# Narrow attentions: scores from 32-row strips of the array, maxima transposed together with the query parts

### What is the reference?

```python
# "first": causal; "last": no mask. H = 16, HD = 8, T = 512
scores = jnp.einsum('bhqd,bhkd->bhqk', q, k) * scale
attn = jax.nn.softmax(scores + mask, axis=-1)
out = jnp.einsum('bhqk,bhkd->bhqd', attn, v)
return out.transpose(0, 2, 1, 3).reshape(b, t, d) @ wo + bo
```

### What was edited?

Both score matmuls contract one head's own rows only: the row scores the 24 rows of its parts, the scores the 32 rows that hold the maxima too. The maxima are written into the two spare columns of the query parts, which are transposed a second time as a whole, 128 columns instead of 8, and copied to a new tile `q_shifted`. `q_alone`, `max_parts`, `max_t`, their memsets and their DMAs are gone; `load_rest`, the load of the later layers' weights, now comes first on the DMA queue of `first`. In the causal layer the two heads' mask matmuls, over all 128 rows, come after both score matmuls.

```diff
-        self.q_alone = sb("q_alone", [P, 2, HEADS, SEQ], BF16)
+        self.q_shifted = sb("q_shifted", [P, 2, GROUPS, SEQ], BF16)
...
         @block.sync
-            (place: 4 DMAs qkt -> q_alone a turn; max: 4 DMAs max_t -> q_alone a group; then load_rest)
+        if causal:
+            def _(sp):
+                core.load_rest(sp)
...
-                if n == 0:
-                    pe.wait_ge(s.q_alone_ready.sem, s.q_alone_ready.at(t, 16 * GH))
+                if n == 0:
+                    stage.after(pe, "parts3")
...
                 for h in range(2):
-                    bank = n % 2 * 2 + h
-                    last = nc.tensor.matmul(PS[:, bank, 0:keys],
-                                            s.q_alone[:, b, GH * g + 2 * half + h, c * P:(c + 1) * P],
-                                            s.qkt[:, b, g, 1, 0:keys], start=True, stop=not causal)
-                    if causal:
-                        last = nc.tensor.matmul(PS[:, bank, keys - P:keys], ident_b[:, :], core.mask[:, :],
+                    first_row = QUAD * (2 * half + h)
+                    rows = slice(first_row, first_row + 3 * HD8)
+                    last = nc.tensor.matmul(PS[:, bank + h, 0:keys], s.qkt[rows, b, g, 0, c * P:(c + 1) * P],
+                                            s.qkt[rows, b, g, 1, 0:keys], start=True, stop=not causal)
+                if causal:
+                    for h in range(2):
+                        last = nc.tensor.matmul(PS[:, bank + h, keys - P:keys], ident_b[:, :], core.mask[:, :],
                                                 start=False, stop=True)
...
                     for c in range(TILES):
-                        last = nc.tensor.transpose(PB[0:2 * GH, STAGE, c * P:(c + 1) * P],
-                                                   s.max_parts[:, g, c, :, :].rearrange("p j r -> p (j r)"),
-                                                   ident_b[:, :])
+                        heads = s.q_parts[:, b, c, GH * g:GH * (g + 1), :]
+                        last = nc.tensor.transpose(PB[:, STAGE, c * P:(c + 1) * P],
+                                                   heads.rearrange("p h r -> p (h r)"), ident_b[:, :])
...
-                    if u == 0:
-                        pe.wait_ge(s.max_placed[g].sem, s.max_placed[g].at(t, 16 * GH))
+                    if u == 0 and g:
+                        stage.after(pe, f"max{g}")
+                    elif u == 0:
+                        pe.wait_ge(s.stage_read.sem, stage.base)
...
                             last = nc.tensor.matmul(PS[:, ST + j % 2, at:at + width],
-                                                    s.qkt[:, b, g, 1, k * P:(k + 1) * P],
-                                                    s.q_alone[:, b, GH * g + j, q0:q0 + width], start=True, stop=True)
+                                                    s.qkt[rows, b, g, 1, k * P:(k + 1) * P],
+                                                    s.q_shifted[rows, b, g, q0:q0 + width], start=True, stop=True)
```

More of the change, by code:

```diff
@@ L146, in __init__ @@
         self.v = sb("v", [P, 2, TILES, HEADS, HD8 + 1])
-        self.q_parts = sb("q_parts", [P, TILES, HEADS, QUAD], BF16)
+        self.q_parts = sb("q_parts", [P, 2, TILES, HEADS, QUAD], BF16)
         self.k_parts = sb("k_parts", [P, TILES, HEADS, QUAD], BF16)
         self.qkt = sb("qkt", [P, 2, GROUPS, 2, SEQ], BF16)
-        self.q_alone = sb("q_alone", [P, 2, HEADS, SEQ], BF16)
+        self.q_shifted = sb("q_shifted", [P, 2, GROUPS, SEQ], BF16)
         self.neg_max = sb("neg_max", [P, GROUPS, TILES, GH])
-        self.max_parts = sb("max_parts", [P, GROUPS, TILES, GH, 2], BF16)
-        self.max_t = sb("max_t", [2 * GH, GROUPS, SEQ], BF16)
         self.probs = sb("probs", [P, KEPT * GH, SEQ])
@@ L166, in __init__ @@
             self.steps = {0: "norm", 3: "xn", 4: "xt", 6: "proj0", 7: "proj1", 9: "proj2", 10: "proj3", 11: "high",
-                          12: "low", 14: "parts0", 15: "parts1", 17: "parts2", 18: "parts3", 19: "place",
+                          12: "low", 14: "parts0", 15: "parts1", 17: "parts2", 18: "parts3",
                           26: "out0", 27: "out1", 29: "out2", 30: "out3", 32: "attn", 34: "wo", 35: "y_norm",
@@ L172, in __init__ @@
             self.steps = {0: "norm", 3: "xn", 6: "xt", 8: "proj0", 10: "proj1", 12: "proj2", 14: "proj3", 15: "high",
-                          16: "low", 19: "parts0", 21: "parts1", 23: "parts2", 25: "parts3", 26: "place",
+                          16: "low", 19: "parts0", 21: "parts1", 23: "parts2", 25: "parts3",
                           35: "out0", 38: "out1", 41: "out2", 44: "out3", 46: "attn", 51: "wo", 52: "y_norm",
@@ L180, in __init__ @@
         self.ready = sig("ready")
-        self.cleared = sig("cleared0"), sig("cleared1")
         self.stage_written, self.stage_read = sig("stage_written"), sig("stage_read")
@@ L186, in __init__ @@
         self.low_ready = sig("low_ready", 2)
-        self.q_alone_ready = sig("q_alone_ready", 16 * GH)
         self.row_scores = sig("row_scores", GROUPS * TILES * 2)
@@ L190, in __init__ @@
         self.max_ready = sig("max_ready", GROUPS)
-        self.max_placed = [sig(f"max_placed{g}", 16 * GH) for g in range(GROUPS)]
         self.scores = sig("scores", n * GH)
@@ L196, in __init__ @@
         self.out_t_ready = sig("out_t_ready", GROUPS)
-    FRONT = "norm xn xt proj0 proj1 proj2 proj3 high low parts0 parts1 parts2 parts3 place".split()
+    FRONT = "norm xn xt proj0 proj1 proj2 proj3 high low parts0 parts1 parts2 parts3".split()
     TAIL = "out0 out1 out2 out3 attn wo y_norm y_add".split()
-    UNSTAGED = "norm xn high low place y_norm y_add".split()
+    UNSTAGED = "norm xn high low y_norm y_add".split()
     def slot(self, i, kind):
@@ L266, in narrow_attention @@
         block = ctx.enter_context(nc.Block())
[L268 to L290, removed]
-                if causal:
[L292 to L301, removed]
+        if causal:
+            @block.sync
+            def _(sp):
+                core.load_rest(sp)
         @block.gpsimd
@@ L305, in _ @@
             nc.gpsimd.memset(s.v[:, :, :, :, HD8:], 1.0)
-            nc.gpsimd.memset(s.q_parts[:, :, :, 3 * HD8:], 0.0)
+            nc.gpsimd.memset(s.q_parts[:, :, :, :, 3 * HD8:], 0.0)
             nc.gpsimd.memset(s.k_parts[:, :, :, 3 * HD8:3 * HD8 + 2], 1.0)
             nc.gpsimd.memset(s.k_parts[:, :, :, 3 * HD8 + 2:], 0.0).then_inc(s.ready.sem, 1)
-            nc.gpsimd.memset(s.q_alone[:, 0, :, :], 0.0).then_inc(s.cleared[0].sem, 1)
             def turn(t, b, kind):
@@ L362, in row_max, with split_maxima @@
                                         ALU.max, negate=True).then_inc(s.row_max.sem, 1)
-            def split_maxima(chain, t, g):
+            def split_maxima(chain, t, b, g):
                 dve.wait_ge(s.row_max.sem, s.row_max.at(t, (g + 1) * TILES * 2))
                 maxima = s.neg_max[:, g, :, :]
-                chain.link(nc.vector.tensor_copy(s.max_parts[:, g, :, :, 0], maxima))
-                nc.vector.tensor_tensor(s.max_parts[:, g, :, :, 1], maxima, s.max_parts[:, g, :, :, 0],
+                parts = s.q_parts[:, b, :, GH * g:GH * (g + 1), :]
+                chain.link(nc.vector.tensor_copy(parts[:, :, :, 3 * HD8], maxima))
+                nc.vector.tensor_tensor(parts[:, :, :, 3 * HD8 + 1], maxima, parts[:, :, :, 3 * HD8],
                                         ALU.subtract).then_inc(s.max_ready.sem, 1)
@@ L389, in step @@
                 elif name == "low":
-                    for a, (parts, first) in enumerate(((s.q_parts, HD8), (s.k_parts, 2 * HD8))):
+                    for a, (parts, first) in enumerate(((s.q_parts[:, b], HD8), (s.k_parts, 2 * HD8))):
                         dve.wait_ge(s.high_ready.sem, s.high_ready.at(t, 2 * a + 1))
@@ L431, in before @@
                     step(chain, stage, name, 0, 0)
-                nc.vector.memset(s.q_alone[:, 1, :, :], 0.0).then_inc(s.cleared[1].sem, 1)
                 if causal:
@@ L437, in before @@
                     if n % (2 * TILES) == 2 * TILES - 1:
-                        split_maxima(chain, 0, n // (2 * TILES))
+                        split_maxima(chain, 0, 0, n // (2 * TILES))
                 links[0] = chain.count
@@ L450, in turn @@
                             if m % (2 * TILES) == 2 * TILES - 1:
-                                split_maxima(chain, t_rows, m % ROWS // (2 * TILES))
+                                split_maxima(chain, t_rows, b if m < ROWS else 1 - b, m % ROWS // (2 * TILES))
                     for name in s.slot(i, kind):
@@ L487, in keep_products, with step @@
                 nc.scalar.activation(s.out_t[:, b, g, :], PS[:, OUT, :], ACT.Copy).then_inc(s.out_t_ready.sem, 1)
-            def step(stage, name, t):
+            def step(stage, name, t, b):
                 if name == "xt":
@@ L494, in step @@
                     stage.after(act, "proj3")
```

(43 more changed lines are left out.)

### What did one profiled run look like?

One profiled execution on the slowest core, in us unless ns is written; L12 is line 12 of the kernel. 1 busy time (PEld: TensorE's weight loads), 2 busy tenths in 40 slices (PEclk: granted clock), 3 DMA queues, 4 the chain that ended last, 5 costly groups with the idle time before them and its releaser, 6 DMA issues. The chain is left out here.

```text
span 2469.2 us, 42438 instructions
## 1 busy us (share of the span) xinstructions
PE 2012.4 (81%) x12552; PEld 1019.1 (41%) x12714; DVE 1722.5 (70%) x3996; ACT 1061.2 (43%) x1981; POOL 640.8 (26%) x1122
## 2 busy tenths in 40 slices
PE   3687888867648988888888989847998989979996
PEld 1344444435524444444444445322233333327774
DVE  4477767747636776877778776847888888844666
ACT  0454545533314433334333433303666666644342
POOL 1122222211124544544444545520000000000000
PEclk9899989978859999999999999966999999989998
DMA  2400000000012222222222212100000000000000
GB/s 51 107 11 11 10 11 10 10 1 0 0 39 65 65 53 53 63 52 61 55 58 51 60 50 65 40 0 10 12 8 10 9 9 9 9 1 5 8 8 13
DMA packets 91639, 72.01 MB, mean 29 GB/s; under 512 B 22113, under 2 KB 89313, under 8 KB 91489
## 3 DMA queue, kind: packets, MB, share of 16 engines
q1 hardware_dynamic: 91488, 70.25, 11.7%
HBM read 8.60 MB, written 2.10 MB: 4 GB/s over the span
## 5 line engine op out<-in xcount | busy, mean ns | idle before, releaser
L482 ACT ACTIVATE last_probs<-banks 128x512 f32<-128x512 f32 x512 | 282.3, 594 | 161.9 <-PE banks L638 127.4
L361 DVE TENSOR_REDUCE last_neg_max<-banks 128x2 f32<-128x1024 f32 x256 | 309.4, 1221 | 56.9 <-PE banks L548 52.8
L1477 ACT ACTIVATE wide_probs<-banks 128x512 f32<-128x512 f32 (+1 forms) x384 | 200.9, 524 | 338.3 <-PE banks L1577 334.7
L1326 DVE TENSOR_REDUCE wide_neg_max<-banks 128x1 f32<-128x128 f32 (+3 forms) x512 | 229.7, 470 | 82.0 <-PE banks L1499 70.3
L482 ACT ACTIVATE first_probs<-banks 128x512 f32<-128x512 f32 (+1 forms) x384 | 190.4, 523 | 194.1 <-PE banks L638 188.3
L361 DVE TENSOR_REDUCE first_neg_max<-banks 128x2 f32<-128x256 f32 (+3 forms) x256 | 204.2, 821 | 85.6 <-PE banks L552 84.0
L1341 DVE RECIPROCAL wide_inverse<-banks 128x128 f32<-128x128 f32 x256 | 241.3, 946 | 8.8 <-PE banks L1522 8.6
L1577 PE MATMUL banks<-wide_q,wide_k 128*128 128x512 bf16 (+2 forms) x1016 | 205.4, 305 | 9.3 <-DMA wide_q<-wide_max_t 6.8
L1511 PE MATMUL banks<-wide_probs,wide_v 128*64 128x512 f32 (+3 forms) x1024 | 183.9, 460 | 3.2 <-POOL wide_probs L1301 3.2
L638 PE MATMUL banks<-last_q_alone,last_qkt 128*128 128x512 bf16 x483 | 167.7, 389 | 23.0 <-ACT last_probs L482 8.7
L548 PE MATMUL banks<-last_qkt,last_q_alone 128*128 128x512 bf16 x490 | 156.5, 399 | 26.0 <-DVE last_neg_max L361 15.1
(11 more groups left out here) (266 smaller groups left out, 3727.9 us busy)
## 6 DMA issues: line engine op xcount, KB each, us to landing
wide_q<-wide_part_high SPq DMA_DIRECT2D x128, 128.0 KB, 2.4
wide_k<-wide_part_high SPq DMA_DIRECT2D x256, 64.0 KB, 2.0
wide_q<-wide_part_low SPq DMA_DIRECT2D x128, 64.0 KB, 2.0
wide_k<-wide_part_low SPq DMA_DIRECT2D x128, 64.0 KB, 2.0
first_q_alone<-first_qkt SPq DMA_DIRECT2D x32, 128.0 KB, 2.6
last_q_alone<-last_qkt SPq DMA_DIRECT2D x32, 128.0 KB, 2.5
first_q_alone<-first_max_t SPq DMA_DIRECT2D x128, 2.0 KB
wide_q<-wide_max_t SPq DMA_DIRECT2D x128, 2.0 KB
```

Source lines behind the costliest of these rows:

```text
L361: nc.vector.tensor_reduce(s.neg_max[:, g, c, 2 * half:2 * half + 2], PS[:, bank:bank + 2, 0:keys], AX.X, ALU.max, negate=True).then_inc(s. ...
L482: nc.scalar.activation(s.probs[:, n % KEPT * GH + j, 0:width], PS[:, ST + j % 2, 0:width], ACT.Exp, scale=scale).then_inc(s.exp_done.sem, 1)
L1326: nc.vector.tensor_reduce(s.neg_max[:, p, c, a:a + 1], PS[:, n % 2, 0:P * (c + 1)], AX.X, ALU.max, negate=True).then_inc(s.row_max.sem, 1)
L1477: nc.scalar.activation(s.probs[:, sub, 0:width], PS[:, ST + i % 2, 0:width], ACT.Exp, scale=scale).then_inc(s.exp_done.sem, 1)
```

### How fast was the old version?

| | |
|---|---|
| time, median of 3 runs | 2478.96 us |
| span of the profiled execution | 2469.2 us |
| time of the profiled execution | none recorded beside its span; the runs took 2470.4, 2478.96 and 2481.78 us |
| busy: PE, DVE, ACT, POOL | 2012.4, 1722.5, 1061.2, 640.8 us |
| `first`, score matmuls from 44.6 to 517.7 us; PE, DVE, ACT busy in 200 to 300 us | 80.87, 72.25, 52.27 us |
| `last`, score matmuls from 1675.9 to 2195.6 us; PE, DVE, ACT busy in 1900 to 2000 us | 92.01, 85.92, 66.90 us |

### What was expected?

Two attention stages of some 475 and 520 us run in lockstep, TensorE busiest, VectorE close behind. 32 + 20 - 24 = 28 us less takes 2479 to about 2450 us, range 2390 to 2500.

### What happened to the run time?

Slower: a run takes 3.2% more time than it did.

The changed kernel takes 2560.76 us (median of four runs, 2546.39 to 2597.97) against 2479.45 us: ratio 1.0324, 95% interval 1.0284 to 1.0363; the slowest of the four, at a mean clock of 0.824 where the others have 0.844 to 0.850, is left out of the ratio. It is 3.2% slower, where 2450 us and a range up to 2500 were forecast.

What follows compares the result with a forecast made beforehand.

Steps and rivals of the forecast that it cites:

- way to the slower side: Both attentions: each change of form costs 0.3 us, adding about 110 us to TensorE, half to the end; 2505 us; slower 0.21.
- Waits for DMAs at the starts of the stages: Start of both attentions: TensorE's waits for DMAs into q_alone give way to short copies; some 32 of 34.4 us go.
- Last attention, 20 us to be gained by concurrency: Paired row scores save 54 us of TensorE, form changes cost 36, overlap adds; half of 40 us reaches the end.
- Causal attention, 24 us to be lost to changes of the array's form: Changes at masks cost 61 us and at steps 36, against 34 saved and 15 by overlap; half of 48 lost.
- 0.12 had been assumed: Both attentions: estimated cost in us of each change of the array's form between strips and full rows.

### Why was the prediction wrong?

**The main cause.** With the score matmuls on strips of 24 and 32 array rows, TensorE ran at 1.2 GHz for half of the two attentions: the mean granted clock fell from 0.93 to 0.70 in the causal one and from 0.99 to 0.80 in the last, some 527 us at the lower level instead of 74. With these matmuls put back to all 128 rows (and the attention weights made uniform) the clock was 0.96 and 0.98 and the kernel took 2431.85 us instead of 2560.76, faster than the 2473.68 of the kernel before.

**The step that failed** is the sum itself, 32 us gained at the starts of the stages, 20 gained in the last attention and 24 lost in the causal one: every term was priced by durations at full clock, and the fall of the clock was put at nothing without a reason. Nothing in the forecast, not even its way to the slower side, moved the clock. The three terms, one by one:

- *Waits for DMAs at the starts of the stages, 32 us to be gained: right, a little small.* With the change's other parts and the full rows the kernel gained 41.8 us (interval of the ratio 0.9808 to 0.9864), and in the changed kernel itself the waits are gone from the trace.
- *Last attention, 20 us to be gained by concurrency: about right at full clock, by an estimate.* One block of keys of four heads, without front or tail steps, took 3.36 us before and 3.08 us after at 2.4 GHz; 128 such blocks a stage make 36 us, if all ran so. But 40% of the stage, 216 us, ran at 1.2 GHz, where the block took 4.62 us, and the stage grew by 42 us. At the ratio of 3.08 to 4.62 the 216 us would have been 144 at full clock, and the stage 30 us shorter than before; this is an estimate, and no run had both scores on strips at full clock throughout.
- *Causal attention, 24 us to be lost to changes of the array's form: the price of a change was right, the loss was another.* A change between strips and full rows cost 0.11 us, 0.12 had been assumed. The masks with their changes are worth 28 us: without them the stage took 489.9 instead of 518.0 us. Yet at full clock a round of four heads without steps took 9.58 us, changes included, against 9.67 before, so no loss shows there. The loss is the 60% of the stage at half clock, 311 us: the part of a round that took 6.66 us at full clock took 9.46 at half, by which ratio the half clock cost about 92 us, an estimate, where the stage grew by 63.4.

The way to the slower side, 0.3 us for each change of form and 2505 us, named a wrong mechanism, and its sum was wrong too. By the forecast's own counts there are 608 changes at the steps of both attentions and 512 at the masks; at 0.18 us more than the assumed 0.12 they add 202 us to TensorE, where the forecast had 110, about what the steps alone make. Half of 202 on top of 2450 is about 2551 us. That this lies near the measured 2560.76 is chance: a change cost 0.11 us. With 512 of these changes taken away the causal attention's clock fell to 0.65, and with the row scores alone on strips, which keeps such changes at every pair, the kernel took 2481.78 us, 0.35% more than before. With the scores alone on strips it was 2563.36 us, with the last attention 27 us longer at a clock of 0.96: there changes of form are left as the likely cost.

**What TensorE did before the clock fell.** Over the whole causal attention its records were open for 459.75 of 518 us (89%) against 363.96 of 454.6 us (80%) before, but that is in part an effect: at half clock the same records are longer. What preceded the fall is read at full clock. The windows view of the last 17 us before the fall at 100.6 us, and of 17 us of the same work, without steps, in the kernel before, which held its clock:

```profile
83.50:100.50 17.00, 15.34 (x152) 5.33 (x151) 12.19 (x19) 11.44 (x24) 5.07 (x12) 1.00 0.01 1
112.00:129.00 17.00, 16.17 (x148) 7.50 (x152) 11.44 (x17) 12.07 (x26) 5.63 (x14) 1.00 0.01 3
```

Busy for 90% of the time on strips, the clock fell; busy for 95% with full rows, it stayed. So there was no long pause before the fall.

The level often goes with the steps that run beside the scores; that they cause it was not shown. In the last attention of the changed kernel, the windows view of the transposes of query and key parts (length, busy time of matmuls and of weight loads, granted clock) shows a stretch of either kind:

```profile
2036.00:2076.00 40.00, 2.48 (x32) 1.80 (x32) 1.00 0.00 0
2216.00:2260.00 44.00, 0.00 (x0) 0.00 (x0) 0.51 0.00 1
```

The first, at full clock, also holds 16 transposes of the outputs and the 8 passes of the output projection; the second, at half clock, holds beside strips, products and the maxima only 4 transposes of outputs. From 2010 to 2035 us the clock was at its lower level while 8 passes of the next turn's projections ran; from 2036 us on it was up again. In the causal attention the fall at 100.6 us came after 17 us with strips, masks, products and maxima alone. Up to 69.9 us the clock had been low as well, by the durations (1.90 us for products at 67.60 us, 1.05 at 83.58), though the windows view gives 1.00 there; the 0.70 is thus slightly too high. The kernel before ran the same kind of stretch in the last attention, from 2132 to 2172 us without front or tail steps, at 1.00 with its scores over 128 rows. In these scores 96 of the 128 rows hold zeros in `q_alone`. Both kernels thus compute the same scores, and the amount of useful work alone does not set the level.

The Trainium skill, page "TensorE: Matmul & The Clock Gate", section "What's actually happening", says that a hardware monitor sets the clock by how busy TensorE has been of late, with the low level as the state after idling. The trace agrees with the two levels; but here the clock fell with matmul records open for 90% of the time, so the share of open records, which is all that the profile shows, does not tell what the clock will be; if that share is meant, the measurement decides against it. The same skill's page "TensorEngine Tiling (Array Packing)", section "Key Properties", says that changing the tiling mode drains TensorE: the 0.11 us agree.

**What stays open.** A filler matmul over 128 rows ahead of every pair, with two more changes of form each, did not bring the clock back though it added work over all rows (0.59 in the causal attention of a run of 2760.63 us; 0.847 over the span of one of 2693.07 us, where the changed kernel has 0.844). Wider masks, without such changes, raised the causal attention's clock to 0.76, while the untouched last one came out at 0.78 instead of 0.80. How changes of form and strips act together on the clock was not separated. The full rows of the changed kernel were tried with uniform attention weights, the strips with the real ones; that data alone move the clock is unlikely, since the kernel before had the real weights and 0.93 and 0.99, but it was not tried.

### What carries over to other kernels?

Packing small contractions onto strips of the array can lower TensorE's clock: look at the granted clock of the stage, not at the busy share, before counting what concurrency saves, since everything else on TensorE then takes longer too (the same products 1.90 instead of 1.05 us). If anything goes on strips, let it be what runs in pairs: with the pairs alone on strips the last attention was 6 us shorter, with the lone matmuls alone on strips 27 us longer. Neither kernel was faster than the one before. When one change joins two ideas, try them apart: here the half that removed copies and DMAs is worth 1.6% (measured with uniform attention weights), and the half with the strips loses more than that.

### What did the runs show of the hardware that was not expected?

- The granted clock fell without a pause in the work: on strips with matmul records open for 90% of the 17 us before the fall, while 95% of 17 us over all rows kept full clock. The means of the causal attention are 0.70 and 0.93.
- Matmuls over 128 rows of which 96 hold zeros kept the clock (0.93 and 0.99 in the kernel before); the same scores from 24 and 32 rows did not (0.70 and 0.80).
- Two row scores on neighbouring strips, 512 columns each, took 0.39 us at full clock, the time of one.
- Taking matmuls over all rows away (the masks) lowered the clock of the stage from 0.70 to 0.65; widening the same masks with zeros raised it to 0.76. Neither moved it back to 0.93. The untouched last attention differed by up to 0.02 between these runs.
